# A GNN edge stage: one edge tile of four embedded with split attributes in place of two, and the order of the waits ahead of z

## The diff under test

Only the first tile of a group (in place of the first of each pair) is embedded by the three split matmuls; the other three tiles go through the plain float32 matmul. The split of two groups' attributes therefore covers 256 columns in place of 512, on ScalarE and on VectorE, and waits for the embedding of the first pair (`emb_done[0]`). In `add_rows` the wait for `msg_lo` is moved from the last to the first place.

```diff
-        attr_hi = sb("attr_hi", [P, 2, 2 * SPLIT], f32r, edge)
-        attr_lo = sb("attr_lo", [P, 2, 2 * SPLIT], f32r, edge)
+        attr_hi = sb("attr_hi", [P, 2, 2 * P], f32r, edge)
+        attr_lo = sb("attr_lo", [P, 2, 2 * P], f32r, edge)
...
-        def apart_tiles(k):
-            return attr_raw[:, k:k + 2, :].rearrange("p g (u e) -> p (g u) e", e=2 * P)[:, :, 0:P]
-        def by_pair(t):
+        def first_tiles(k):
+            return attr_raw[:, k:k + 2, 0:P]
+        def by_group(t):
             return t.rearrange("p (u e) -> p u e", e=P)
...
                 if g.gr >= 4:
-                    act.wait_ge(emb_done[1], g.gr - 2)
-                a.activation(by_pair(attr_hi[:, g.half[0], :]), apart_tiles(g.k), ACT.Copy).then_inc(attr_hi_done, 1)
+                    act.wait_ge(emb_done[0], g.gr - 2)
+                a.activation(by_group(attr_hi[:, g.half[0], :]), first_tiles(g.k), ACT.Copy).then_inc(attr_hi_done, 1)
...
                 if g.gr >= 4:
-                    dve.wait_ge(emb_done[1], g.gr - 2)
-                v.tensor_tensor(by_pair(attr_lo[:, g.half[0], :]), apart_tiles(g.k), by_pair(attr_hi[:, g.half[0], :].bitcast(f32)),
+                    dve.wait_ge(emb_done[0], g.gr - 2)
+                v.tensor_tensor(by_group(attr_lo[:, g.half[0], :]), first_tiles(g.k), by_group(attr_hi[:, g.half[0], :].bitcast(f32)),
                                 ALU.subtract).then_inc(attr_lo_done, 1)
...
             def add_rows(g, p):
+                if 2 * g.gr + p >= 3:
+                    dve.wait_ge(msg_lo_done, 2 * g.gr + p - 2)
                 dve.wait_ge(rows_in[g.slot(p)], 32 * g.lap + 16 * g.in_pair(p))
                 dve.wait_ge(emb_done[p], g.gr + 1)
                 if g.gr == 0 and p == 0:
                     dve.wait_ge(rows_in[g.next(1).slot(0)], 32)
-                if 2 * g.gr + p >= 3:
-                    dve.wait_ge(msg_lo_done, 2 * g.gr + p - 2)
...
                 o = embedded(g, p)
-                if g.in_pair(p) == 2:
-                    t.matmul(o[:, D:2 * D], attr_raw[:, g.k, (2 * p + 1) * P:(2 * p + 2) * P], we_raw[:, :], start=True, stop=True)
-                place, second = g.half
-                three(o[:, 0:D], (attr_hi[:, place, :], attr_lo[:, place, :]), (slice(None), slice((2 * second + p) * P, (2 * second + p + 1) * P)),
-                      (we_hi, we_lo), (slice(None), slice(0, D)), True, True).then_inc(emb_done[p], 1)
+                for e in range(g.in_pair(p) - 1, -1, -1):
+                    if 2 * p + e:
+                        last = t.matmul(o[:, e * D:(e + 1) * D], attr_raw[:, g.k, (2 * p + e) * P:(2 * p + e + 1) * P], we_raw[:, :],
+                                        start=True, stop=True)
+                    else:
+                        place, second = g.half
+                        last = three(o[:, 0:D], (attr_hi[:, place, :], attr_lo[:, place, :]),
+                                     (slice(None), slice(second * P, (second + 1) * P)), (we_hi, we_lo), (slice(None), slice(0, D)), True, True)
+                last.then_inc(emb_done[p], 1)
```

More of the change, by code:

```diff
@@ L15 @@
 ATTR_PAIRS = ATTRS // 2
-SPLIT = 2 * P
 NG = 4 * -(-EDGES // (4 * EG))
```

## What the kernel has to compute

```python
h = jnp.maximum(_layernorm(x, axis=-1), 0.0)
edge_emb = edge_attr @ W_edge + b_edge               # 20000 x 128 @ 128 x 512
msg = jax.nn.relu(h[src] + edge_emb)
aggr = jax.ops.segment_sum(msg, dst, num_segments=N)
h2 = (1.0 + eps) * h + aggr
# then two Linear-LayerNorm-GELU layers, a residual and LayerNorm,
# a feed-forward block with residual and LayerNorm, and x + the whole
```

## The kernel as it stood

| | |
|---|---|
| time, median of 3 runs (lowest, highest) | 497.8 us (495.93, 500.74) |
| the profiled execution: time, span | 498.03 us, 496.2 us |
| granted TensorE clock | 0.998 |
| PE busy over the span | 452.4 us (91%) |
| DVE busy over the span | 401.4 us (81%) |
| ACT busy over the span | 308.8 us (62%) |
| POOL busy over the span | 268.9 us (54%) |
| busy from 160 to 200 us: PE, DVE, ACT, POOL | 39.08, 38.02, 35.82, 31.17 of 40 us |
| busy from 80 to 120 us: PE, DVE, ACT, POOL | 38.23, 37.57, 34.45, 31.17 of 40 us |
| tiles scattered a second time (`msg_lo`, `onehot_first`), 150 to 250 us | 18, beside 73 with `onehot` |
| waits of the embedding for `z`, 60 to 250 us, by PSUM tensor | 4.4 us (`ps_u`) and 1.4 us (`ps_t`) |

### One profiled run, no edit

The page is one execution under the profiler, slowest core; times in us unless marked ns, Lnnn a source line. Parts: engine busy times, 40 slices in busy tenths (PEclk is TensorE's granted clock), DMA queues, the critical chain, the costliest instruction groups (busy, mean ns, idle before and its releaser), DMA issues.

```text
span 496.2 us, 7508 instructions
## 1 busy us (share of the span) xinstructions
PE 452.4 (91%) x1941; PEld 338.5 (68%) x1941; DVE 401.4 (81%) x558; ACT 308.8 (62%) x580; POOL 268.9 (54%) x291
## 2 busy tenths in 40 slices
PE   1079999999999999999889999999999999999994
PEld 0046655556566666667568888888888898888884
DVE  7969989999999999999965777779989755752675
ACT  5728878887988889998826555566665673033000
POOL 4278777777777777777104455245553551410332
PEclk9999999999999999999999999999999999999999
DMA  7878888777778777776267332434432140220122
GB/s 273 286 243 294 284 305 250 236 236 238 244 251 260 238 244 238 238 240 192 81 202 244 100 104 94 169 100 145 146 94 68 42 129 1 85 86 0 42 86 85
DMA packets 31446, 85.53 MB, mean 172 GB/s; under 512 B 4608, under 2 KB 4944, under 8 KB 31376
## 3 DMA queue, kind: packets, MB, share of 16 engines
q0 software_dynamic: 12560, 41.17, 27.4%
q1 hardware_dynamic: 18816, 43.51, 25.6%
HBM read 72.07 MB, written 5.24 MB: 156 GB/s over the span
## 4 chain that ended last, share of the span: by engine, by line
PE 35%; DVE 24%; POOL 18%; issue 11%; DMA 5%; ACT 3%; DVEq 0%; ACTq 0%; SPq 0%; POOLq 0%
POOL rows L545 17%; DVE z L1027 9%; PE ps_u L1233 7%; PE ps_u L1235 7%; PE ps_u L1234 7%; DVE msg_lo L1035 7%; PE ps_t L1233 4%; PE ps_t L1234 4%; PE ps_t L1235 4%; DVE work L1092 2%; PE ps_t L1395 2%; DMA w_raw<-in_W 2%; PE ps_t L1259 1%; DMA xin<-in_x 1%; DMA rows<-gather_table,src_idx 1%
## 5 line engine op out<-in xcount | busy, mean ns | idle before, releaser
L545 POOL DMA_INDIRECT rows<-gather_table,src_idx x157 | 166.9, 1063 | 56.8 <-issue 47.5
L736 ACT ACTIVATE msg_hi<-z 128x1024 fp32r<-128x1024 f32 (+1 forms) x79 | 82.6, 1046 | 28.7 <-DVE z L1027 28.1
L1035 DVE SCALAR_TENSOR_TENSOR msg_lo<-z,msg_hi 128x1024 fp32r<-128x1024 f32 (+1 forms) x79 | 96.1, 1218 | 2.6
L551 POOL TENSOR_TENSOR var_eps<-mv,eps_t 128x1 f32<-128x1 f32 x40 | 21.4, 536 | 136.2 <-ACT squares L794 77.6
L1243 PE MATMUL ps_u<-we_raw,attr_raw 128*128 128x512 f32 x104 | 55.7, 617 | 26.7 <-DVE attr_lo L924 21.6
L1027 DVE TENSOR_TENSOR z<-ps_u,rows 128x1024 f32<-128x1024 f32 (+1 forms) x53 | 64.3, 1213 | 9.6 <-DMA rows<-gather_table,src_idx 4.7
L1233 PE MATMUL ps_u<-w_hi,lhs_lo 128*128 128x512 f32 x160 | 64.5, 403 | 1.0 <-DVE lhs_lo L1077 1.0
L1235 PE MATMUL ps_u<-w_hi,lhs_hi 128*128 128x512 f32 x160 | 62.6, 391 | 0.0
L1234 PE MATMUL ps_u<-w_lo,lhs_hi 128*128 128x512 f32 x160 | 62.3, 390 | 0.0
L1259 PE MATMUL ps_t<-msg_lo,onehot 128*128 128x512 f32 x149 | 59.0, 396 | 1.5 <-ACT onehot L658 1.0
L1259 PE MATMUL ps_t<-msg_hi,onehot 128*128 128x512 f32 x149 | 58.2, 391 | 0.0
(11 more groups left out here) (168 smaller groups left out, 1023.9 us busy)
## 6 DMA issues: line engine op xcount, KB each, us to landing
attr_raw<-in_attr_t SPq DMA_DIRECT2D x20, 512.0 KB, 4.9
w_raw<-in_W SPq DMA_DIRECT2D x24, 256.0 KB, 3.1
tile_in<-mid SPq DMA_DIRECT2D x10, 512.0 KB, 3.5
res<-in_x SPq DMA_DIRECT2D x20, 256.0 KB, 2.6
xin<-in_x SPq DMA_DIRECT2D x5, 512.0 KB, 6.2
out<-work SPq DMA_DIRECT2D x10, 256.0 KB, 2.0
rows<-gather_table,src_idx POOLq DMA_INDIRECT x157, 4.2
gather_table<-tab SPq DMA_DIRECT2D x4, 512.0 KB, 3.5
```

Of the source, the lines that this page charges most:

```text
L545: g.indirect_dma_start(rows[:, group.r, e % TPG, :], None, gather_table[:, :], bass.IndirectOffsetOnAxis(src_idx[:, e:e + 1].bitcast(u32), ...
L736: a.activation(pair(msg_hi, g, p), summed(g, p), ACT.Relu).then_inc(msg_hi_done, 1)
L1035: v.scalar_tensor_tensor(pair(msg_lo, g, p), summed(g, p), 0.0, pair(msg_hi, g, p).bitcast(f32), ALU.max, ALU.subtract).then_inc(msg_lo_do ...
```

## A guess before measuring

VectorE was to pace the edge stage to about 145 us, TensorE after; 3 us gained first and about 3 us lost later cancel, and the moved wait counts 1 us: 496.8 us, between 491.5 and 502.0.

## Measured

The kernel now needs 1.3% less time.

The changed kernel took 492.06 us (median of 10 runs, 490.55 to 493.67) against 498.25 us (median of 10 runs, 495.93 to 501.39) of the kernel before: a ratio of 0.9868, 95% interval 0.9841 to 0.9894. The medians lie 6.2 us apart, a gain of 1.3% (by the interval 5.3 to 7.9 us). The profiled execution took 490.95 us, with a span of 489.1 us and a granted TensorE clock of 0.996.

What follows compares the result with a forecast made beforehand.

Steps and rivals of the forecast that it cites:

- who paces, and the unit costs: Edge stage: VectorE leads, TensorE close behind; a plain matmul costs 0.87 us, a split one 0.23 us.
- TensorE's period of 10.3 us: TensorE in the edge stage: two groups take 9.9 us before the change and 10.3 us after, without tiles scattered twice.
- half of attr_lo: VectorE's attribute split: half of its 0.69 us goes, about 0.32 us for two groups, 3 us over some ten periods.
- the second half gives 3 us back: Edge stage from 145 to 245 us: TensorE needs 101 us after the change and leads, so this half grows about 3 us.
- 97 us of TensorE's work against 98 us of VectorE's: Edge stage from 145 to 245 us, before the change: VectorE's 98 us just hides TensorE's 97 us.
- the added 0.18 us a group: TensorE's embedding: three split matmuls (0.69 us) become one plain (0.87 us) in each group, 0.18 us more.
- the moved wait is worth about 1 us: Wait for msg_lo ahead of z: 0.1 us a pair, at most 4 us over 40 first-half pairs, counted as 1 us.
- a gain of over 1%: Whole kernel: the outcome of being faster by over 1%, given a chance of 0.15.

## Review

### Why the time fell by 1.3% where no change beyond 1% was called likeliest

**The main cause.** In the kernel before, VectorE paced the edge stage and TensorE had idle time. The change shortened VectorE's period for two groups of edge tiles (four pairs) from 10.86 to 10.28 us, in two nearly equal parts. With the wait for msg_lo moved to the first place and nothing else, the kernel took 494.37 us against 498.32 (ratio 0.9927, interval 0.9906 to 0.9948). With the attribute change and nothing else it took 494.7 us (0.9925, 0.9897 to 0.9953). Both together took 492.06 us against 498.25 (0.9868, 0.9841 to 0.9894). Up to the 60th of 79 pairs every four pairs came 0.58 us sooner; behind that TensorE held the pace and nothing more was won. The edge stage ended 6.95 us earlier, and the span fell by 7.1.

**Right: who paces, and the unit costs.** The prediction said that VectorE leads with TensorE close behind. In the kernel before z never waited for an embedding between 60 and 240 us, and TensorE waited 5.8 us for z. In the changed kernel TensorE works without a break from 104 us on; as it embeds up to three pairs ahead, z waits for it only from 196 us on. A plain float32 matmul was put at 0.87 us and a split one at 0.23; the chain shows 0.86 and 0.23. TensorE's period of 10.3 us came out as 10.24.

**Not foreseen: the gathers.** The chain of the kernel before runs over GpSimd's gathers until 132 us, and the prediction has no word on them. They run back to back, 0.30 us apart, and follow VectorE's steps: with nothing but VectorE's wait moved their mean fell from 1.06 to 1.02 us. The kernel before waited 1.8 us for rows from 60 to 240 us, the changed one 0.5 us, so that a little over 1 us of the gain came by that way.

**Right in kind, a little large: half of attr_lo.** Halving it was to give 0.32 us a period. The narrower instruction went from 0.69 to 0.42 us, 0.27 us, for half the columns do not halve its time, and the pair around it gained 0.26 us.

**Wrong: the second half gives 3 us back.** The prediction added up 97 us of TensorE's work against 98 us of VectorE's from about 145 us on, and so left TensorE 1 us of slack, which the added 0.18 us a group would overrun. A kernel with TensorE's added work, but VectorE still splitting all 512 columns, took 494.51 us, 0.14 us above the kernel with the same work on VectorE and TensorE unburdened (494.37 us). So 6.6 us of added matmul time cost nothing that can be measured. From z of pair 40 to z of pair 78 the kernel before took 102.9 us, with the wait moved alone 100.3, with TensorE's added work on top 100.7, and with the whole change 101.0: the second half was shortened by 1.9 us, not lengthened by 3. TensorE's slack there was thus at least 2.5 us (what the moved wait alone took away) and near 5 us with the added work hidden (18 x 0.17 = 3.1 us, of which 0.4 showed). A part of what was counted as work of that stretch had been done ahead of it: embeddings run some three pairs ahead of z, 3 x 1.55 = 4.7 us. That this is the whole of the error was not tested apart. TensorE's burden did set a cap: from pair 60 on four pairs took 10.90 us, with VectorE able to do 10.28, and z waited 3.1 us in all for embeddings.

**Wrong: the moved wait is worth about 1 us.** The 0.1 us between msg_lo and z had been seen, and "at most 4 us" named for it; it was then discounted to 1, for want of knowing whether the new place would take it away, and because TensorE was thought to lead in the second half. It took away all of it, 1.36 to 1.26 us, and was worth 3.6 us (0.73% of 498.3), in the second half too.

**How near the forecast came, and why.** Up to z of pair 40 the change gained 5.1 us, where 3 us and a part of 1 were forecast; behind it, it gained 1.9 us where 3 were to be lost. These two differences, about 1 and 5 us, are what separates the forecast 496.8 us from 492.06; they were read in the profiled executions, which lie 0.9 us further apart (7.1 us) than the medians (6.2 us). The measured time still lies inside the stated range of 491.5 to 502.0, 0.6 us from its lower end, and a gain of over 1% had been given a chance of 0.15. With 3 us booked as a loss in the second half, where 1.9 us were gained, it is in part luck that the range held.

**What the wait is.** z waits for the msg_lo instruction that stands directly ahead of it on the same engine. In the compiled program the wait written first is carried by z itself, and the others stand in an instruction of their own ahead of it. Before, the msg_lo wait stood among those others. With the wait written second (so in the other instruction, but not last) z came 1.32 us behind msg_lo, so the order among them counts too. With a count one lower, so that z does not wait for the instruction ahead of it at all, z came 1.15 us behind. The Trainium skill, on the page "VectorE: DVE Perf Modes", section "The DRAIN you can't avoid", says of eight tensor_copy in a row that a semaphore after each of them costs nothing extra. Here, where z also waits for its neighbour's semaphore, the same two instructions stand 1.15, 1.26, 1.32 or 1.36 us apart by that wait, and for them the measurement decides. The same section says that a next instruction which is not held starts earlier, and there this case's trace agrees: without the wait z started 1.15 us behind a msg_lo of 1.23 us, ahead of its end.

### What to carry to other kernels

Where one engine's chain paces a stage, measure the distance from start to start between its instructions, not only their durations: 0.1 us behind one in two instructions was half of this change, and cost one moved line. Put the wait that ends last where the instruction itself carries it, here the first place. Before an added load on the second engine is booked as a loss, give that load alone to the kernel and leave the first engine as it was; here it was nearly free, and only limited how much further the first engine's gain could reach. Two sums of work that lie within 1% of each other (97 and 98 us here) do not say which engine will lead, where one engine can run ahead of the other.

### What the runs showed of the hardware that was not expected

Taking away z's wait on its neighbour made each step of VectorE shorter (1.15 us from msg_lo to z) and the kernel slower: 506.17 us against 498.32 (1.0177, 1.0119 to 1.0234) with the wait last, 507.95 us in one run with it first. The gather instructions of GpSimd grew from a mean of 1.02 and 1.00 us to 1.12 and 1.15 us, with single ones of 1.98 us, and z waited 19.3 and 20.5 us for rows between 60 and 240 us, against none and 0.5 us in the kernels that were the same but for this wait. In the kernels where VectorE leaves a gap at every step, the gathers instead follow its steps: from start to start they stand 1.26 us apart in the changed one, as VectorE's instructions do, and by turns 1.25 and 1.37 us in the kernel before, where VectorE's stand 1.26 and 1.36 us apart. What was shown, by two such kernels, is that gathers last longer when VectorE's instructions overlap; that the two engines contend for a port is the likely reason, and no run here isolates it. There was little room to begin with: the shortest gathers, 0.95 us and 0.30 us ahead of them, take 8 x 1.25 = 10.0 us for two groups, against VectorE's 10.28. The Trainium skill, on the page "SBUF — State Buffer", section "Who interferes with whom", says that a VectorE instruction with two SBUF inputs contends with a GpSimd instruction that reads SBUF, and that the ports which the two share are an exclusive lock. msg_lo has two such inputs, and the long gathers are in keeping with it, but which of the two VectorE instructions holds them up was not tried.
